# The lane-number row of a graph kernel's one-hots, read from PSUM

## The edit

A copy of the row of lane numbers is put into columns 384 to 511 of the PSUM tile `pa`, by ScalarE, three times: before "weighted", before "plain_hist" and before "heads", since `project` and the softmax write `pa` between them. The one-hots of `sum_by_lane` and of its histogram read the row there. Their other operand and their output stay in SBUF.

```diff
+        lanes_near = pa[:, 384:384 + P]
...
+        def lanes_to_psum():
+            with nc.Block() as block:
+                @block.scalar
+                def _(act):
+                    nc.scalar.copy(lanes_near, lanes_free[:, :]).then_inc(s.act, 1)
+                    n.act += 1
+                    act.wait_ge(s.act, n.act)
...
                         nc.vector.tensor_tensor(
                             onehot[:, slot * GROUP:(slot + 1) * GROUP, :],
-                            lanes_free[:, :].unsqueeze(1).to_broadcast([P, GROUP, P]),
+                            lanes_near.unsqueeze(1).to_broadcast([P, GROUP, P]),
...
                                 nc.vector.tensor_tensor(
-                                    lo, lanes_free[:, :].unsqueeze(1).to_broadcast([P, GROUP, P]),
+                                    lo, lanes_near.unsqueeze(1).to_broadcast([P, GROUP, P]),
...
                                     nc.vector.tensor_scalar(
-                                        hi[:, j, :], lanes_free[:, 0:NB], scratch[:, bass.ds(at + (S + j), 1)],
+                                        hi[:, j, :], lanes_near[:, 0:NB], scratch[:, bass.ds(at + (S + j), 1)],
...
                                     made = nc.vector.tensor_tensor(
-                                        onehot[:, j % (2 * GROUP), :], lanes_free[:, :],
+                                        onehot[:, j % (2 * GROUP), :], lanes_near,
...
+        lanes_to_psum()
         sum_by_lane("weighted", 0, FX, x, 0)
...
+        lanes_to_psum()
         sum_by_lane("plain_hist", 1, H, d.hop1, 1)
...
+        lanes_to_psum()
         sum_by_lane("heads", 3, 2 * FX)
```

## The program it belongs to

```
src, dst: 412500 edges, sorted by dst
x = LN(x + segment_sum(x[src] * w, dst))                         # "weighted"
h = segment_sum((x @ W1)[src] * norm, dst) + b1                  # "plain_hist"
x = LN(x + segment_sum((h @ W2)[src] * norm, dst) + b2)          # "plain_dups"
e = (x[src] + edge_attr) @ W;  a = softmax by dst of the scores of e
x = LN(x + relu(batch_norm(mean of heads of segment_sum(e * a, dst))))   # "heads"
x = LN(x + normalized(x) + segment_sum(a' * normalized(x)[dst], src))    # scatter
```

## Where the time went without the edit

| | before |
|---|---|
| median of three runs | 26462.38 us |
| span of the profiled execution | 26449.6 us |
| POOL busy | 19467.1 us (74%), 20123 instructions |
| PE busy | 12397.0 us (47%) |
| DVE busy | 11106.5 us (42%) |
| ACT busy | 3045.2 us (12%) |
| first POOL gather of "weighted" to last of "plain_dups" | 204.5 to 13239.3 us |
| "heads", first to last one-hot | 17870.5 to 19762.1 us |
| DVE one-hots of four steps, L706 | x2498, 698 ns each |

### Profiler output for the unedited kernel

One profiled execution on the slowest core, in us unless ns is written; L12 is line 12 of the kernel. 1 busy time (PEld: TensorE's weight loads), 2 busy tenths in 40 slices (PEclk: granted clock), 3 DMA queues, 4 the chain that ended last, 5 costly groups with the idle time before them and its releaser, 6 DMA issues. The chain is left out here.

```text
span 26449.6 us, 316173 instructions
## 1 busy us (share of the span) xinstructions
PE 12397.0 (47%) x54698; PEld 11580.9 (44%) x54699; DVE 11106.5 (42%) x36910; ACT 3045.2 (12%) x11920; POOL 19467.1 (74%) x20123
## 2 busy tenths in 40 slices
PE   3333333677777533333333333326664444444443
PEld 2333333666666533333333333325554444444442
DVE  2222223555555555555544444458872111111112
ACT  1222221000000000000000000004441111111111
POOL 6777776777777777777757777755546888888885
PEclk6555555555555555555555555557775555555555
DMA  2111111100000122222245545542214555555555
GB/s 36 25 25 25 25 25 22 42 6 6 6 6 6 25 58 58 59 58 58 59 101 129 129 128 129 129 118 59 58 50 78 88 87 86 87 87 87 87 87 96
DMA packets 1862170, 1677.75 MB, mean 63 GB/s; under 512 B 1275672, under 2 KB 1423896, under 8 KB 1861496
## 3 DMA queue, kind: packets, MB, share of 16 engines
q1 hardware_dynamic: 893882, 1172.43, 15.6%
q0 software_dynamic: 908352, 394.20, 15.3%
q10 hardware_dynamic: 59904, 110.78, 1.1%
HBM read 1409.78 MB, written 266.19 MB: 63 GB/s over the span
## 5 line engine op out<-in xcount | busy, mean ns | idle before, releaser
L630 POOL DMA_INDIRECT rows<-hop,idx x6656 | 6549.1, 984 | 2091.3 <-issue 2089.2
L1179 POOL DMA_INDIRECT scattered<-rows,idx x3328 | 5255.9, 1579 | 1163.9 <-issue 885.7
L759 DVE TENSOR_TENSOR acc<-acc,sums 128x16 f32 (+2 forms) x13312 | 2837.0, 213 | 5886.1 <-PE sums L801 4556.0
L801 PE MATMUL sums<-rows,onehot 128*128 128x16 f32 x13312 | 3136.3, 376 | 3915.6 <-DMA rows<-hop,idx 3781.3
L801 PEld LDWEIGHTS sums<-rows,onehot 128*128 128x128 f32 x13312 | 2965.5, 328 | 4201.6 <-DVE acc L759 2595.9
L630 POOL DMA_INDIRECT rows<-in_x,idx x3328 | 3279.3, 985 | 1064.9 <-issue 988.1
L630 POOL DMA_INDIRECT rows<-nodes,idx x3328 | 3245.4, 975 | 1102.5 <-issue 869.9
L1218 PE MATMUL pa<-side,onehot 128*128 128x65 f32 x6656 | 1631.0, 424 | 3190.2 <-ACT side L1264 3189.2
L1218 PEld LDWEIGHTS pa<-side,onehot 128*128 128x128 f32 x6656 | 1487.6, 329 | 3324.1 <-ACT side L1264 1789.0
L801 PE MATMUL sums<-side,onehot 128*128 128x65 f32 x6656 | 1614.6, 421 | 2703.3 <-ACT side L680 2568.3
L923 PE MATMUL pa<-er,onehot 128*128 x6656 | 1549.7, 355 | 2793.2 <-DVE onehot L882 2793.2
(11 more groups left out here) (233 smaller groups left out, 11637.1 us busy)
## 6 DMA issues: line engine op xcount, KB each, us to landing
bcast<-src_rows SPq DMA_DIRECT2D x832, 512.0 KB, 4.6
bcast<-lane SPq DMA_DIRECT2D x832, 512.0 KB, 4.0
summed_edges<-side ACTq DMA_DIRECT2D x416, 260.0 KB, 2.1
rows<-hop,idx POOLq DMA_INDIRECT x6656, 2.4
side<-in_edge_attr SPq DMA_DIRECT2D x3328, 32.0 KB
rows<-summed_edges SPq DMA_DIRECT2D x208, 260.0 KB, 2.7
side<-summed_edges SPq DMA_DIRECT2D x208, 260.0 KB, 2.7
rows<-in_x,idx POOLq DMA_INDIRECT x3328, 2.5
```

What stands on the lines that cost most here:

```text
L630: pool.indirect_dma_start(out=rows[:, k % RING, 0:width], out_offset=None, in_=table, in_offset=bass.IndirectOffsetOnAxis(ap=idx[:, k:k + ...
L759: nc.vector.tensor_tensor(to, to, sums[:, j % SUMS, 0:width], ALU.add).then_inc(s.adds, 1)
L801: nc.tensor.matmul(sums[:, j % SUMS, 0:width], onehot[:, j % (2 * GROUP), :], of, start=True, stop=True).then_inc(s.matmuls, 1)
L1179: pool.indirect_dma_start(out=d.scattered[t], out_offset=bass.IndirectOffsetOnAxis(ap=idx[:, k:k + 1], axis=0), in_=rows[:, k % RING, :], ...
```

## Timing with the edit

The kernel now needs 1.8% less time.

The kernel with the change takes 25971.09 us (median of 4 runs, 25962.82 to 25977.59) against 26464.21 us for the kernel before (median of 4 runs) on the same chip: a ratio of 0.9815, 95% interval 0.9803 to 0.9826, or 493 us less. Forecast were 26110 us, 350 us less.

A forecast was written before the change was run, and what follows sets the result against it. The prediction took GpSimd's gathers to bound the three summing walks and VectorE to lie on the loop in "heads". Gains of 320 + 40 less 10 us for copies made 350 us: 26110 us, between 25960 and 26320.

The forecast's parts named there:

- GpSimd sets the pace of the three walks: In "weighted", "plain_hist" and "plain_dups", GpSimd is the bound at 985 ns of issuing per gather; VectorE has slack.
- The row that the mechanism was read from: Gather timings: 0.95 us beside an add with a PSUM operand, 1.30 us beginning during an SBUF compare; read as SBUF contention.
- The gathers: Three summing walks: 39 ns off each of 9984 gathers would save 390 us; 320 us taken, as some SBUF reads remain.
- Heads: VectorE's one-hots there lose about 23 ns, 77 us over 3328; about half shortens the time, 40 us.
- The three copies of the row into PSUM: Three small copies with their blocks, estimated to add 10 us.
- the forecast's way to a slower kernel: Gather spread has another cause, "heads" one-hots 40 ns longer from PSUM: about 26540 us; chance of over 0.2% slower 0.06.

## Looking back

### Why the prediction was right in direction and low in size

**The main cause.** VectorE's compare of two SBUF tensors held up GpSimd. While the row of lane numbers lay in SBUF, one gather in the three summing walks ("weighted", "plain_hist" and "plain_dups") took 984 to 985 ns of GpSimd on the mean, though the median was 944: some began while a compare ran and waited up to 530 ns. With the row in PSUM the means are 947 and 943 ns, and 388 us of GpSimd's time go, in stages where the next gather only waits for the last one to be issued. With the row in a second SBUF tile instead, the kernel took 26494 us against 26480, and gathers took 988 ns: it is PSUM that counts, not the place within SBUF. The gathers of the score walk, a later one whose VectorE instructions the change does not touch, stayed at 973 to 975 ns.

The Trainium skill (SBUF — State Buffer, Who interferes with whom) says that a VectorE instruction with two SBUF inputs contends with a GpSimd instruction that reads SBUF, and that the second to issue waits until the first is done. The trace agrees: in the first walk all 478 gathers that began 50 to 500 ns into a compare waited, until 560 to 574 ns after its start, within its 698 ns, and a gather that had begun before a compare was not held up by it. The same section infers that tensor_tensor does not stall a DMA, as making descriptors needs the write side; for these indirect DMAs, which read their indices from SBUF, the measurement decides: 985 to 943 ns.

**That GpSimd sets the pace of the three walks** held: the stages became shorter by 140 and 248 us, just what the gathers lost.

**The row that the mechanism was read from** was read in part only. The forecast compared a gather of 0.95 us beside an add with one of 1.30 us that began during a compare. But the first ran beside a compare too, which began 0.45 us after the gather. So running side by side was not enough; the gather had to begin second.

**The gathers** were put at 320 us and gave 388. The forecast took 39 ns off each of 9984 gathers, 390 us, and held 70 us back for what goes on reading SBUF, above all the count of twins in "plain_dups", a VectorE instruction on two SBUF tensors of 128 elements for each gather. The step that failed was the size of the 70 us. That count does still hold gathers up, but little: with the change a gather of that walk takes 950 ns on the mean, 7 more than in the two other walks, which is 23 us, and at most 1073. That 39 ns fits as the mean of the three walks is in part luck, since a gather lost 42, 67 and 9 ns in them.

The reason that the count costs little is in its length. A compare of 512 elements could hold a gather up for 530 ns, a count of 128 elements for 129, about 1 ns per element either way. But a short one is also met more seldom: an estimate from a wait that begins anywhere in the 1.25 us between gathers gives 530² / (2 x 1250) = 112 ns for each compare and 129² / 2500 = 7 ns for each count. Measured were 7 ns for a count. For a compare they were 4 x 42 = 168 ns in the first walk (one per four gathers), 4 x (67 - 5) / 2 = 124 in the second (two per four gathers, less the 5 ns of the histogram's 98-wide tensor_scalar) and 4 x 9 = 36 in the third, 113 on the mean of the four, so that four times the length cost 16 times as much. The walks differ by how the starts fall: in the third, before the change, 219 gathers began within 50 ns after the start of a compare, and 6 of them were held up. The 98-wide tensor_scalar was small as well: put back into SBUF alone, it cost 5 ns per gather, 18 us over the stage.

**"Heads"**, where VectorE makes a one-hot and an add for every step and takes turns with TensorE on groups of four, was put at 40 us and gave 100 (1892 to 1792), the larger miss in proportion. The one-hot lost 24 ns as forecast (310 to 286). The step that failed was to count half of it, since VectorE waits for TensorE in turn; and the sum had no term for TensorE's clock. With the one-hots of "heads" alone put back into SBUF, all 100 us came back; with GpSimd slowed by 185 ns per group of four, none did. So it is VectorE's one-hot that the stage gains by. Counted in the two traces from the first one-hot of a group of four to that of the next, a group with the granted clock at 2.4 GHz throughout took 1827 ns before and 1733 after (medians of 337 and 472 groups). That is 94 ns, about all that four one-hots lost (4 x 24 = 96) and not half. The other groups ran at 1.2 GHz or saw both levels. The clock is the other part: it was 0.78 in the stage whenever the one-hots took 310 or 311 ns and 0.84 to 0.85 whenever they took 286, and the matmuls' mean fell from 360 to 336 ns. No run moved the clock without the one-hot, so how the 100 us divide stays open.

**The three copies of the row into PSUM** were put at 10 us, too much: between the last gather of the first walk and the first of the second there were 139.9 us before and 140.9 after, with one of the three copies, each of 269 ns, among them.

**That one-hots get slower from PSUM,** the forecast's way to a slower kernel, did not come for the compares of two tensors: 698 to 692 ns for 512 elements. It came for the 98-wide tensor_scalar, 345 to 372 ns (335 with this one alone put back into SBUF), where VectorE is not awaited.

### What to carry to other kernels

Where GpSimd is the pace, issuing indirect DMAs or computing, compare the mean of its instructions with their median: a tail above a flat median, beside VectorE instructions with two SBUF tensors, is time to be won, and a constant operand put into PSUM won it here at no cost to VectorE (698 ns before, 692 after, for 512 elements). Long instructions do most of the harm, so those are to be moved first. Before a gain on one of two engines that alternate is halved, look whether one of them fills most of the loop by itself: VectorE was busy for 1535.53 of the 1892 us of "heads", and at 2.4 GHz a group of four kept 94 of the 96 ns.

### What the runs showed of the hardware

- Reading one operand of a 128x512 tensor_tensor from PSUM cost VectorE nothing (698 ns before, 692 after), while a 128x98 tensor_scalar got slower by 27 ns.
- Which of the two began first decided. Before the change, in "weighted", all 478 gathers that began 50 to 500 ns into a compare of two SBUF tensors were held up; of 455 gathers during which one began, none took more than 12 ns above the median.
- The wait goes both ways: in "heads" the one-hots of VectorE lost 24 ns and GpSimd's 65-element products 46 ns (339 to 293) by the same change.
- TensorE's granted clock followed a change on VectorE, from 0.78 to 0.84 in "heads", though TensorE was busy for a smaller share of the stage (1285.83 of 1892 us, then 1169.58 of 1792).
